# Attention and expert block: another front for the first two sequences, weight scales in two groups, and low parts of odd units on VectorE

**Profiler page.** The page is one execution under the profiler, slowest core; times in us unless marked ns, Lnnn a source line. Parts: engine busy times, 40 slices in busy tenths (PEclk is TensorE's granted clock), DMA queues, the critical chain, the costliest instruction groups (busy, mean ns, idle before and its releaser), DMA issues.

```text
span 392.6 us, 5752 instructions
## 1 busy us (share of the span) xinstructions
PE 330.7 (84%) x1960; PEld 169.3 (43%) x1960; DVE 295.1 (75%) x493; ACT 236.2 (60%) x413; POOL 243.4 (62%) x228
## 2 busy tenths in 40 slices
PE   8733443897996997999987999999979999999994
PEld 6532321443543452445543454455534544444441
DVE  5989967898988499686785486877775867777772
ACT  4563502679658765569647745588477456666662
POOL 6439521358957676548958677549378575666562
PEclk9995856899899699999999899999999999999998
DMA  3990011000001010000001100000000000000000
GB/s 89 331 347 23 1 45 37 0 0 3 0 13 30 15 29 0 2 27 2 2 12 30 27 15 0 2 28 3 0 2 0 3 0 2 26 1 2 0 1 27
DMA packets 13713, 11.51 MB, mean 29 GB/s; under 512 B 2674, under 2 KB 11636, under 8 KB 13684
## 3 DMA queue, kind: packets, MB, share of 16 engines
q1 hardware_dynamic: 13684, 11.15, 9.5%
HBM read 7.74 MB, written 1.05 MB: 22 GB/s over the span
## 4 chain that ended last, share of the span: by engine, by line
PE 41%; POOL 7%; issue 5%; ACT 4%; DVE 3%; POOLq 0%; ACTq 0%; DVEq 0%
PE ps L888 12%; PE ps L890 12%; PE ps L889 12%; POOL hl L331 4%; POOL xn L283 2%; PE ps L811 1%; PE ps L789 1%; ACT hh L463 1%; ACT q_op L396 1%; ACT sg L457 1%; POOL rstd L277 1%; DVE r_sum L581 1%; ACT prob L402 1%; PE ps L829 1%; DVE h L708 1%
## 5 line engine op out<-in xcount | busy, mean ns | idle before, releaser
L331 POOL TENSOR_TENSOR hl<-h,hh 128x512 f16<-128x512 f32 x128 | 150.0, 1172 | 110.0 <-ACT hh L463 109.5
L457 ACT ACTIVATE sg<-ps,fac 128x512 f32<-128x512 f32 x128 | 87.8, 686 | 78.9 <-PE ps L890 78.1
L702 DVE SCALAR_TENSOR_TENSOR gated<-sg,ps 128x512 f32<-128x512 f32 x128 | 87.7, 685 | 50.8 <-ACT sg L457 49.8
L888 PE MATMUL ps<-xh,w 128*128 128x512 f16 x256 | 99.5, 389 | 2.6 <-DVE gated L702 1.6
L889 PE MATMUL ps<-xl,w 128*128 128x512 f16 x256 | 99.1, 387 | 0.0
L890 PE MATMUL ps<-xh,w 128*128 128x512 f16 x256 | 99.1, 387 | 0.0
L708 DVE SCALAR_TENSOR_TENSOR h<-ps,gated 128x512 f32<-128x512 f32 x128 | 88.6, 692 | 12.3 <-DVE gated L702 0.9
L463 ACT CAST hh<-h 128x512 f16<-128x512 f32 x128 | 78.3, 612 | 8.2 <-DVE h L708 7.7
L888 PE MATMUL ps<-hh,w 128*128 128x512 f16 x128 | 49.7, 388 | 1.4 <-POOL hl L331 1.4
L890 PE MATMUL ps<-hh,w 128*128 128x512 f16 x128 | 49.1, 384 | 0.0
L889 PE MATMUL ps<-hl,w 128*128 128x512 f16 x128 | 49.0, 383 | 0.0
(11 more groups left out here) (110 smaller groups left out, 346.5 us busy)
## 6 DMA issues: line engine op xcount, KB each, us to landing
w<-in_L_ffn_Wg SPq DMA_DIRECT2D x4, 512.0 KB, 8.8
w<-in_L_ffn_Wu SPq DMA_DIRECT2D x4, 512.0 KB, 8.2
w<-in_L_ffn_Wd SPq DMA_DIRECT2D x4, 512.0 KB, 9.4
q_op<-q_hi SPq DMA_DIRECT2D x48, 32.0 KB, 1.9
out_rows<-y_sb SPq DMA_DIRECT2D x4, 256.0 KB, 2.2
x_sb<-in_x SPq DMA_DIRECT2D x3, 256.0 KB, 7.2
q_op<-q_lo SPq DMA_DIRECT2D x24, 32.0 KB, 1.9
x_sb<-in_x SPq DMA_DIRECT2D x2, 128.0 KB, 2.4
```

Source lines behind the costliest of these rows:

```text
L331: pool.tensor_tensor(hl[i % 4][:, :], h32[:, i % 4, :], hh[i % 4][:, :], ALU.subtract).then_inc(s_hl, 1)
L457: nc.scalar.activation(sg[i % 2][:, :], ps[:, u % 2, :], ACT.Tanh, scale=fac[:, 0:1]).then_inc(s_sg, 1)
L702: nc.vector.scalar_tensor_tensor(out=gated[i % 2][:, :], in0=sg[i % 2][:, :], scalar=1.0, in1=ps[:, u % 2, :], op0=ALU.add, op1=ALU.mult). ...
L888: nc.tensor.matmul(dst, w16[:, m, e, cols], hi, start=start, stop=False)
```

**Old kernel.**

| what | us |
|---|---|
| time, median of 3 | 394.1 |
| time of the profiled execution | 394.4 |
| its span in the trace | 392.6 |
| TensorE busy | 330.7 (84%) |
| VectorE busy | 295.1 (75%) |
| ScalarE busy | 236.2 (60%) |
| GpSimd busy | 243.4 (62%) |
| first matmul of the unit loop | at 67.57 |

**Reference program.**

```python
x = x + xattn(layernorm(x), ctx, ctx)      # 16 heads of width 8, with biases
x = x + ffn(layernorm(x))

def xattn(q, k, v):
    qh, kh, vh = heads(q @ Wq + bq), heads(k @ Wk + bk), heads(v @ Wv + bv)
    attn = softmax(einsum('bhqd,bhkd->bhqk', qh, kh) * 8 ** -0.5, axis=-1)
    return merge(einsum('bhqk,bhkd->bhqd', attn, vh)) @ Wo + bo

def ffn(x):                                # 8 experts, hidden 128 -> 512 -> 128
    return sum((silu(x @ Wg[e]) * (x @ Wu[e])) @ Wd[e] for e in range(8))
```

**Patch.**

- Front: keys of the first two sequences are made apart from the rest. Their attention uses the probabilities and the values in fp32 (`first_values`, 18 columns with the sums in two of them) in place of bf16 and fp16 parts. The other sequences' keys and values follow behind it, and the last two value parts are made in the first chunk of the loop.
- Scales: experts 0 to 3 and 4 to 7 have a scale of their own. The second group's maxima and factors are made in the first chunk of the loop, on VectorE. The sum of the first four experts is copied out of PSUM (`first_experts_out`) before the second four are added up.
- Loop: the second sequence's attention starts 9 units into a chunk, was 10; several steps stand one or two units later. The rows of the second layer norm (`rows2`) move from GpSimd to VectorE, the high part of the maxima from VectorE to ScalarE and its low part to GpSimd.
- Low parts: from the second chunk on, the low part of an odd unit is made on VectorE, behind the next unit's products; even ones stay on GpSimd.

```diff
-        OFF = (0, 10)
+        OFF = (0, 9)
+        LAST = 22
+        def low_on_dve(i):
+            return i >= UN and i % 2 == 1
...
         @block.gpsimd
...
-            add_bo(1)
-            prob_low(0, 0, 2)
-            prob_low(0, 2, 4)
...
-            prob_low(1, 0, 2)
-            prob_low(1, 2, 4)
...
             def attention(b, s):
+                if s == 4:
+                    max_low(b)
...
-                if 18 <= s < 20:
-                    rows2(b, s - 18)
...
-                    if c + k > 0:
+                    if c + k > 0 and not low_on_dve(c * UN + k - 1):
                         low(c * UN + k - 1)
...
-            low(NC * UN - 1)
...
         @block.scalar
...
+            def exps(b, r, bank):
+                act.wait_ge(s_st_ps, n_exp(b, r))
+                if b == CB - 1:
+                    act.wait_ge(s_fv, r + 1)
+                if b > CB:
+                    act.wait_ge(s_pl, n_part(b - 1, r))
+                nc.scalar.activation(prob[:, r, :], ps[:, bank, :], ACT.Exp).then_inc(s_p, 1)
...
+            for r in range(R):
+                exps(0, r, SH0_BANK[0][r])
+            for r in range(R):
+                shift_rows(1, r, MT0_BANK)
+            exps(1, 0, SH0_BANK[1][0])
+            exps(1, 1, SH0_BANK[1][1])
+            out_T(0)
+            exps(1, 2, SH0_BANK[1][2])
+            exps(1, 3, SH0_BANK[1][3])
+            for r in range(R):
+                key_high(r)
+            out_T(1)
+            rows_high(0)
...
+                    if c == 0 and u > 0 and e + 1 < E:
+                        if e + 1 == EA:
+                            act.wait_ge(s_fac, 2)
+                        weight_high(u - 1, e + 1)
+                    if c == 0 and k < 4:
+                        value_mid(k // 2, k % 2)
+                    if k == EA * FT + 2:
+                        first_experts_out(c)
...
         @block.vector
...
+            norm_stats(4, 8, s_x[2], 3)
+            for e in range(2):
+                weights_max(e)
+            first_norm_out(0)
+            weights_max(2)
+            residual(0)
+            norm2(0)
+            rows2(0)
+            first_norm_out(1)
+            for r in range(R):
+                key_low(r)
+            residual(1)
+            norm2(1)
+            rows_low(0)
+            weights_max(3)
...
+            weights_top(0)
+            rows2(1)
+            weights_top_all(0)
...
+            factors(0)
...
-            for e in range(3):
-                weights_max(e)
-            norm_out(0)
-            for e in range(3, 5):
-                weights_max(e)
...
-            for e in range(5, 8):
-                weights_max(e)
...
+            def low(i):
+                dve.wait_ge(s_hh, i + 1)
+                nc.vector.tensor_tensor(hl[i % 4][:, :], h32[:, i % 4, :], hh[i % 4][:, :], ALU.subtract).then_inc(s_hld, 1)
...
                 if s == 20:
+                    rows2(b)
+                if s == 22:
                     rows_low(b)
...
                     hidden(i, u)
+                    if i > 0 and low_on_dve(i - 1):
+                        low(i - 1)
                     for b, s in pieces(c, k):
                         attention(b, s)
...
+                    if c > 0 and k == 2:
+                        y_out(c - 1)
...
-                    if c == 0 and u < 3 and e + 1 < E:
-                        weight_low(u, e + 1)
+                    if c == 0 and u > 0 and e + 1 < E:
+                        weight_low(u - 1, e + 1)
+                    if c == 0 and k in (4, 5, 6, 7):
+                        dve.wait_ge(s_v2, 4)
+                        value_last(k % 4 // 2, k % 2)
+                    if c == 0 and k in (1, 3, 5, 7):
+                        weights_max(EA + k // 2)
+                    if c == 0 and k == 8:
+                        weights_top(1)
+                    if c == 0 and k == 10:
+                        weights_top_all(1)
+                    if c == 0 and k == 12:
+                        factors(1)
+            low(NC * UN - 1)
+            y_out(NC - 1)
...
         @block.tensor
...
+            def first_values(b, r):
+                pe.wait_ge(s_p, n_exp(b, r))
+                for t in range(T):
+                    for a in range(2):
+                        c0 = (t * PAIRS + 2 * r + a) * VC
+                        mm = nc.tensor.matmul(ps[:, O0_BANK[b], c0:c0 + VC], prob[:, r, LQ * a + P * t:LQ * a + P * t + P], v_first[:, b, 2 * r + a, :],
+                                              start=True, stop=True)
+                mm.then_inc(s_fv, 1)
...
-                if s == 14:
+                if s == 16:
                     pe.wait_ge(s_xl, b)
                     values(b)
-                if s == 16:
+                if s == 18:
                     project(b)
-                if s == 20:
+                if s == 22:
                     rows2_T(b)
```

More of the change, by code:

```diff
@@ L39, in build @@
     KT_TILES = B * LK // P
+    VC = 2 * DH + 2
+    EA = 4
     assert D == P and 2 * LK == P and FT == 4 and CH == 512 and NT == 16 and CB == 2 and UN == 32
@@ L84, in build @@
         k_rows = sb("k_rows", [P, R, B, LK], F32R)
-        v_part = [sb(f"v_part{n}", [P, B, PAIRS, 32], BF16) for n in range(3)]
+        v_first = sb("v_first", [P, CB, PAIRS, VC])
+        v_part = [sb(f"v_part{n}", [P, B - CB, PAIRS, 32], BF16) for n in range(3)]
         v_ones = sb("v_ones", [P, 2, 32], BF16)
@@ L97, in build @@
         wmaxe = sb("wmaxe", [P, 3, E])
[L98 to L102, removed]
+        wmax = sb("wmax", [P, 2, 3])
+        wmaxd = sb("wmaxd", [3, 2, 4])
+        wexp = sb("wexp", [P, 2, 3])
+        wscale = sb("wscale", [P, 2, 3])
+        fac = sb("fac", [P, 2, 8])
+        r_nat = sb("r_nat", [P, T * PAIRS, 2])
         sg = [sb(f"sg{i}", [P, CH]) for i in range(2)]
@@ L108, in build @@
         hl = [sb(f"hl{u}", [P, CH], F16) for u in range(4)]
+        yA = sb("yA", [P, CH])
         yT = sb("yT", [P, CH])
@@ L119, in build, with n_exp, n_part, n_kop @@
         Y_BANK, SC_BANK, SH_BANK = 4, 5, 6
[L120 to L126, removed]
-        OFF = (0, 10)
+        K0_BANK, V0_BANK, XT0_BANK, MT0_BANK = 0, 7, 6, 0
+        Q0_BANK = ((2, 3, 4, 5), (4, 5, 6, 7))
+        S0_BANK = ((0, 1, 2, 3), (2, 3, 4, 5))
+        SH0_BANK = ((1, 6, 1, 6), (2, 3, 2, 3))
+        O0_BANK = (7, 4)
+        X0_BANK = (6, 1)
+        KR_BANK = (5, 0, 7, 5)
+        VR_BANK = 2
+        WM_BANK = (7, 7)
+        O_BANK = 7
+        X2_BANK = X0_BANK + (O_BANK,) * (B - CB)
+        XT_BANK = (None, 5, SH_BANK, SH_BANK)
+        QC_BANK = (None, 0, SH_BANK, SH_BANK)
+        OFF = (0, 9)
+        LAST = 22
         def pieces(c, k):
-            return [(CB * c + CB + n, k - OFF[n]) for n in range(CB) if c + 1 < NC and 0 <= k - OFF[n] <= 21]
+            return [(CB * c + CB + n, k - OFF[n]) for n in range(CB) if c + 1 < NC and 0 <= k - OFF[n] <= LAST]
         def n_max(b, r):
             return 2 * b + r // 2 + 1 if b < CB else 2 * CB + R * (b - CB) + r + 1
+        def n_exp(b, r):
+            return R * b + r + 1
+        def n_part(b, r):
+            return R * (b - CB) + r + 1
+        def n_kop(b):
+            return J if b < CB else J + 2 * ((b - CB) // 2 + 1)
+        def low_on_dve(i):
+            return i >= UN and i % 2 == 1
+        def n_low(i):
+            return sum(low_on_dve(n) == low_on_dve(i) for n in range(i + 1))
         s_table = sem("table_loaded")
@@ L189, in _ @@
             sp.dma_start(ctx_sb, c_view).then_inc(s_ctx, 16)
-            for b in range(CB):
-                sp.dma_start(x_by_b[:, b:b + 1], x_view[:, b:b + 1]).then_inc(s_x[b], 16)
+            sp.dma_start(x_by_b[:, 0:1], x_view[:, 0:1]).then_inc(s_x[0], 16)
             sp.dma_start(wk_sb[0:DC, :], Wk).then_inc(s_wk, 16)
@@ L202, in _ @@
             sp.dma_start(wo_sb[:, :], Wo).then_inc(s_wo, 16)
-            for e in range(0, E, 2):
+            for e in range(2, E, 2):
                 weights(e)
@@ L298, in _ @@
             pool.wait_ge(s_vone, 5)
[L299 to L302, removed]
             add_bo(0)
@@ L306, in _ @@
                 norm_rows(1, t)
-            add_bo(1)
-            prob_low(0, 0, 2)
-            prob_low(0, 2, 4)
+            root2(0)
+            pool.wait_ge(s_kl, R)
+            pool.wait_ge(s_mask, 2)
             for h in range(2):
                 key_operand(2, h)
-            prob_low(1, 0, 2)
-            prob_low(1, 2, 4)
-            root2(0)
+            add_bo(1)
+            root2(1)
             for h in range(2):
                 key_operand(3, h)
-            root2(1)
             def attention(b, s):
[L320 to L324, removed]
+                if s == 4:
+                    max_low(b)
+                if 9 <= s < 13:
+                    prob_low(b, s - 9)
+                if 13 <= s < 15 and b + 2 < B:
+                    key_operand(b + 2, s - 13)
+                if s == 19:
                     root2(b)
```

(217 more changed lines are left out.)

277 lines of the change are left out of this document (125 added, 152 removed).

**After the run.** The edit cost 1.1% of the run time.

The kernel after takes 397.72 us (median of its runs, lowest 397.08) against 394.15 us before on the same chips: a ratio of 1.0106, with a 95% interval of 1.0074 to 1.0138. It is 1% slower; 374 us was forecast. One of its 14 executions took 683.82 us and is left out of the ratio. The profiled execution took 397.25 us, its span is 395.5 us.

What follows compares the result with a forecast made beforehand. The prediction took the front as a chain where TensorE mostly waits for other engines, and expected TensorE's work to cover VectorE's added low parts: 394.1 - 20 + 5 - 4 - 1 = 374 us, range 366 to 382.

Steps and rivals of the forecast that it cites:

- 20 us off the front: Before the loop: dropped probability splits (8.4 us), four moved maxima (6.7) and value splitting (5, estimated) start it near 48 us.
- 5 us given back in the first chunk: First chunk: of some 9 us of new VectorE work only about 4 fit into its idle time, plus 5 us.
- 4 us won at the borders of the chunks: Three chunk borders: row scaling, 0.79 us a tile on GpSimd, goes to VectorE two units ahead of the transposition, minus 4 us.
- 1 us at the end: Kernel end: the last low part, 1.15 us on GpSimd, priced like 0.69 us on VectorE, minus 1 us with what follows.
- nothing paid for the low parts on VectorE: Last three chunks: 48 low parts of 0.69 us add 33 us to VectorE, expected to be covered by TensorE's work.
- The forecast's rival: Loop: low parts wait for ScalarE's copy, two thirds of 33 us delay the next gate, 396 us; slower by over 0.2%: 0.06.

**Why the prediction was wrong.**

The forecast was a sum: 20 us off the front, 5 us given back in the first chunk, 4 us won at the borders of the chunks, 1 us at the end, and nothing paid for the low parts on VectorE; 394.1 - 20 + 5 - 4 - 1 = 374. The direction was wrong too. With what the stages of the traces show it reads 394.1 - 10.6 + 10.7 - 3.6 + 6.4 = 397.0, and 397.7 was measured.

The main cause of the outcome: the loop does start 10.6 us earlier, but the first chunk gives all of it back (103.2 us instead of 92.5), and the low parts of odd units on VectorE then cost 6.4 us in the later chunks, more than the 3.6 us that the rest of the new loop wins. Four parts were taken away, each alone. With all low parts back on GpSimd the kernel took 390.3 us, 7.4 less than with the whole change, and was 0.9% faster than the kernel before. With the exponentials and values of the first two sequences in fp16 it took 391.8, 0.6% faster than before. With the low part of the next queries made earlier in VectorE's order it took 393.1, and with the maxima of experts 4 to 7 over one eighth of the columns 393.4, both level with the kernel before. With all four it took 373.4; two of these edits leave work out.

- **The loop should start some 20 us earlier, near 48 us.** This step failed first. It started at 57.0. I summed the removed work of VectorE and GpSimd and asked nothing of TensorE, as it had mostly waited in the old front. In the new one it is the full engine: 27.2 of the 29 us from 18 to 47 us are busy (13.2 before), all of it in fp32, and from 25 us on at half clock. The product of probabilities and values alone held the start up by 5.2 us: in fp16 the first gate came at 51.8.
- **Of 9 us of new VectorE work in the first chunk only 4 fit into its idle time: plus 5 us.** Near for the maxima: with 5.6 us less of them the chunk was 4.4 us shorter. But VectorE had 13.5 us more to do in this chunk, not 9, and the chunk lost 10.7, because the step left out a wait: TensorE stood still for 6.2 us between unit 0 and unit 1 for the query operand of the next attention. Its copies wait for the low part of the queries, which now came 0.8 us ahead of the first gate, where the old kernel issued the copies 18.6 us ahead of it. With that one operation earlier in VectorE's order the wait was 0.95 us, the first chunk 5.3 us shorter and the time 4.6 us less.
- **The row scaling moved to VectorE: minus 4 us over three borders of chunks.** The mechanism held: TensorE's waits for GpSimd's row scaling, 5.9 us in chunk 0 and 6.9 in chunks 1 and 2, are gone. With the low parts on GpSimd the three later chunks together took 217.7 us, against 221.3 before, 3.6 less. Only two of the three borders lie in them; what the first won is hidden in the loss of chunk 0, so that the 4 us agree in part by luck.
- **The low parts add 33 us to VectorE, and TensorE's work covers them.** This step, with the lost first chunk, gave the wrong sign. The price of one was right (0.68 us for most, 0.77 in the mean), and most of the 33 us were covered, but 6.4 us were not. A low part stands in VectorE's order ahead of the row maximum that TensorE's next scores wait for, and where GpSimd was at work it took up to 1.62 us; one such pair made TensorE wait 1.49 us. The forecast's rival had the low parts delay the next unit's gate and two thirds of their time come through; it was a fifth, and TensorE waited for the row maxima (3.9 us) and for VectorE's row scaling (3.1 us), not for the gate.
- **Minus 1 us at the end, where the last low part goes to VectorE.** Nothing: the end behind the last tanh took 9.7 us in both, as the last sum went to VectorE with the last low part. With the low part alone moved it took 9.3 us.

The 20 us of the first step were also too large by themselves, as the timeline of the kernel before shows (start, us, engine, line, operation; in brackets the idle time before it and what ended it):

```profile
36.52 0.83 PE L811 MATMUL ps<-p_hi,v_part 128*32 128x256 f16 x12 [1.45 <-POOL p_lo L273]
...
44.03 4.21 POOL L273 TENSOR_TENSOR p_lo<-prob,p_hi 128x1024 f16<-128x1024 f32 x2 [5.66 <-ACT p_hi L408]
...
54.16 0.37 PE L879 MATMUL ps<-ident,wmax 128*3 128x128 f32 x1 [10.56 <-DVE wmax L671]
...
55.67 0.83 PE L811 MATMUL ps<-p_hi,v_part 128*32 128x256 f16 x12
```

The forecast took off 4.21 us of GpSimd's low parts of the probabilities for each of the first two sequences, 8.4 us, and the maxima on top. But for the first sequence's low parts (`p_lo`) TensorE waited only 1.45 us. The second's were done at 48.24, and the product that reads them came at 55.67, because TensorE first waited until 54.16 for the maxima, which stand ahead of it in its order. So low parts and maxima ran side by side in part and were counted one after the other. The 3.8 us that are left between 51.8 and the forecast 48 were not taken apart.

**What to carry to other kernels.**

When a front is shortened, the question is not only what is taken away but which engine is full in what is left, and at which clock, and what used to be done long before it was needed: a copy with 18 us to spare becomes a wait as soon as the consumer comes earlier. An engine with idle time in the mean is no free place for more work; what counts is what stands behind the new operation in that engine's order, and who waits for it. Where several moves go together, read the loop chunk by chunk, so that a gain and a loss of the same size don't hide one another.

**What the runs showed of the hardware.**

TensorE was busy all of the 3.5 us from 28.5 to 32 us, its weight loads too, and 10.59 of the 11 us from 36 to 47 us, and was still granted half of its clock there (0.50, which is 1.2 of 2.4 GHz). Being busy in the records did not bring the clock back in these stretches.

A matmul with only 18 moving columns is not cheap in fp32:

```profile
22.61 2.15 PE L936 MATMUL ps<-v_first,prob 128*128 128x18 f32 x16
```

These sixteen records (eight matmuls) took 2.15 us here, with a granted clock of 0.94 from 18 to 25 us; sixteen more from 32.78 us on took 3.44 us at half clock, and from 18 to 36 us the weight loads were busy 15.37 of 18 us. The same eight matmuls in fp16 took 0.41 us, also at half clock.

VectorE's subtraction with both inputs in SBUF took 0.68 us in most of 48 cases. Nine took from 0.78 to 1.62 us, and all nine had begun while GpSimd was in an operation of its own.
